# Six padding writes of a decoder kernel: two blocks of three, or one behind each group's loads

## The diff under test

The helper `fill` now issues one of the six writes (half `h`, unit `u`) and not the three of a half. The loop over groups calls it once behind the loads of each of groups 1 to 6, in the order (0,0), (0,1), (0,2), (1,0), (1,1), (1,2); before, it called it behind the loads of groups 2 and 5 for three writes each. Bytes, destinations and waits are the same.

```diff
-FILL_0 = 2
-FILL_1 = 5
...
-            def fill(h):
+            def fill(h, u):
                 sp.wait_ge(s["consts"], CONSTS)
                 rows = hrows[h].rearrange("(m u p) r -> u p m r", u=FU, p=P)
-                for u in range(FU):
-                    sp.dma_start(rows[u], spread(pad[:, u, :], 1, FT // FU)).then_inc(s["zfill"], 16)
+                sp.dma_start(rows[u], spread(pad[:, u, :], 1, FT // FU)).then_inc(s["zfill"], 16)
 
             for g in range(1, NG):
                 if g + 1 < NG:
                     load_xT(g + 1)
                 for e in splits(g):
                     load_expert(e)
                 load_c(g)
-                if g == FILL_0:
-                    fill(0)
-                if g == FILL_1:
-                    fill(1)
+                if g <= HALVES * FU:
+                    fill(*divmod(g - 1, FU))
```

## The program it belongs to

```python
x = x + attn(layernorm(x), k, v)              # gelu(scores / norm * sqrt(1024)) @ v, bank of 1024
x = x + xattn(layernorm(x), ctx, ctx, ...)    # softmax attention, 77 context tokens
h = rms_weight * rms(layernorm(x))            # 4096 rows of 128
top_w, top_i = top_k(softmax(h @ gate_w.T), 2)
a, g = h @ w1[e].T, h @ w3[e].T               # for each expert e, 448 wide
out = sum over the two chosen e of top_w * ((silu(a) * g) @ w2[e].T)
x = x + out
```

## Where the time went without the edit

| | before |
|---|---|
| time, median of 3 (lowest to highest) | 481.11 us (479.27 to 482.01) |
| profiled execution: time / span | 481.85 us / 480.0 us |
| TensorE busy | 391.3 us, 82% of the span |
| VectorE / ScalarE / GpSimd busy | 277.4 / 224.3 / 219.6 us |
| granted TensorE clock, mean | 0.911 |
| HBM read / written | 22.08 MB / 16.59 MB |
| chain that ended last | PE 51%, POOL 20%, DVE 9%, DMA 8%, issue 8% |

### Its profile

How to read it: one execution, slowest core, us unless ns; L and a number is a source line. 1 busy time by engine, 2 the same in 40 slices (tenths; PEclk the granted TensorE clock), 3 DMA queues, 4 the chain that set the end, 5 groups by cost and what they waited for, 6 DMA issues and landing times.

```text
span 480.0 us, 8968 instructions
## 1 busy us (share of the span) xinstructions
PE 391.3 (82%) x2322; PEld 319.0 (66%) x2323; DVE 277.4 (58%) x895; ACT 224.3 (47%) x481; POOL 219.6 (46%) x222
## 2 busy tenths in 40 slices
PE   4589997199999885880796899999999999999800
PEld 3456565176767653660685799888899999999700
DVE  0433146036454754152368988767788888888635
ACT  1234577066676463551363355454455555555500
POOL 1031454042423138674121677677733368873332
PEclk9679999599999997986597999999999999999965
DMA  8710329912194001111010222222221432113252
GB/s 245 214 59 1 92 59 210 174 32 77 58 181 83 2 30 45 45 39 50 13 27 23 60 76 82 66 72 83 71 58 50 136 104 88 49 55 94 71 186 88
DMA packets 44025, 38.99 MB, mean 81 GB/s; under 512 B 5248, under 2 KB 37888, under 8 KB 44000
## 3 DMA queue, kind: packets, MB, share of 16 engines
q1 hardware_dynamic: 39456, 29.34, 26.1%
q0 software_dynamic: 4544, 9.35, 5.4%
HBM read 22.08 MB, written 16.59 MB: 81 GB/s over the span
## 4 chain that ended last, share of the span: by engine, by line
PE 51%; POOL 20%; DVE 9%; DMA 8%; issue 8%; ACT 2%; SPq 0%; DVEq 0%; POOLq 0%; ACTq 0%
PE s L386 19%; POOL hrows L1186 12%; PE o_acc L403 8%; POOL yrows L1226 5%; PE gb L593 5%; DMA xT_s<-xT 3%; PE gb L595 2%; DVE xa L1087 2%; PE tb L590 2%; PE ab L590 2%; PE vb L590 1%; DMA hrows<-hk,pos 1%; PE gb L412 1%; POOL scales L1125 1%; PE vb L468 1%
## 5 line engine op out<-in xcount | busy, mean ns | idle before, releaser
L1226 POOL DMA_INDIRECT yrows<-ysb,target x78 | 75.5, 967 | 88.3 <-DVE ysb L1046 79.4
L593 PE MATMUL gb<-w,turned_hi 112*128 x312 | 98.9, 364 | 1.4 <-DVE ysb L1046 1.4
L1186 POOL DMA_INDIRECT hrows<-hk,pos x64 | 61.9, 967 | 31.2 <-issue 30.3
L644 ACT ACTIVATE shared<-s 128x512 f32<-128x512 f32 x64 | 37.7, 597 | 77.8 <-PE s L386 77.8
L386 PE MATMUL s<-w_hi,hT_hi 128*128 x156 | 69.2, 444 | 1.1 <-DVE hT_lo L1034 1.0
L403 PE MATMUL o_acc<-shared,vN_s 128*128 128x512 f32 x128 | 69.2, 632 | 1.0 <-ACT shared L644 1.0
L595 PE MATMUL gb<-w,turned_lo 112*128 x312 | 69.6, 223 | 0.0
L593 PEld LDWEIGHTS gb<-w,turned_hi 112*128 112x128 f32 x312 | 62.2, 199 | 6.6 <-issue 1.9
L595 PEld LDWEIGHTS gb<-w,turned_lo 112*128 112x128 f32 x312 | 60.0, 192 | 0.0
L386 PE MATMUL s<-w_hi,hT_lo 128*128 x156 | 58.3, 374 | 0.0
L386 PE MATMUL s<-w_lo,hT_hi 128*128 x156 | 57.9, 371 | 0.0
(11 more groups left out here) (177 smaller groups left out, 822.1 us busy)
## 6 DMA issues: line engine op xcount, KB each, us to landing
hrows<-silu SPq DMA_DIRECT2D x6, 838.5 KB, 14.3
hrow<-hrows SPq DMA_DIRECT2D x78, 64.5 KB
hk<-yrows SPq DMA_DIRECT2D x8, 512.0 KB, 4.0
w_raw<-w13T SPq DMA_DIRECT2D x8, 448.0 KB, 3.7
xT_s<-xT SPq DMA_DIRECT2D x8, 256.0 KB, 7.6
out<-xa SPq DMA_DIRECT2D x8, 256.0 KB, 2.3
w_raw<-w2T SPq DMA_DIRECT2D x8, 224.0 KB, 4.3
yrows<-ysb,target POOLq DMA_INDIRECT x78
```

The source lines that it names most:

```text
L593: nc.tensor.matmul(gbank[:, 0:2 * P], aT_hi[:, u, c, :], w2_2[:, bass.ds(at_c, 2 * P)], start=(c == 0), stop=False)
L644: nc.scalar.activation(gated[:, c % 2, :], sbank[c % 2][:], ACT.Gelu).then_inc(s["gelu_done"], 1)
L1186: G.indirect_dma_start(hrows[h], bass.IndirectOffsetOnAxis(pos[k][:, t:t + 1], 0), hk_rows[:, t, :], None).then_inc(scattered[h][k], 16)
L1226: G.indirect_dma_start(yrows[m // FT], bass.IndirectOffsetOnAxis(target[:, m:m + 1], 0), ysb[:, m % FU, :], None).then_inc(y_free[m % FU], 16)
```

## Timing with the edit

The edit saved 2.7% of the run time.

| | before | after |
|---|---|---|
| time, median (lowest to highest) of 4 runs | 480.69 us (479.27 to 482.01) | 466.44 us (466.36 to 470.54) |
| ratio, 95% interval | | 0.9725 [0.9665, 0.9785] |
| profiled execution: time / span | 481.85 / 480.0 us | 466.53 / 464.7 us |
| TensorE busy | 391.3 us | 388.5 us |
| granted clock, mean | 0.911 | 0.93 |

At the medians the kernel is 14.3 us faster; the ratio of 0.9725 puts the gain at 2.75%, and its interval at 2.2 to 3.4%. The forecast was 469.5 us, 3.1 us above the measured median, and a gain of 11.6 us, 2.6 us less than came.

A forecast was written before the change was run, and what follows sets the result against it. The loss was TensorE's wait for group 4's xT load behind three writes: 12.95 + 1.4 = 14.3 us, less new waits of 2 and 0.7 us, gives 11.6 us; 481.1 - 11.6 = 469.5 us, between 465.5 and 474 us.

The forecast's parts named there:

- The cause of the gain: TensorE's 12.95 us idle before group 4's gram product, its xT load queued behind three writes, would be won.
- The restart of the clock: The stretch behind that idle ran 21.46 us at clock 0.92, the next 20.10 us at 1.00: 1.4 us.
- The second block is free: TensorE waits for no other xT load in the trace, so splitting the second three writes brings nothing.
- All of the gain reaches the end: What follows is a TensorE and GpSimd chain that only starts earlier, so all 11.6 us should reach the end.
- The cost of the new waits: One write ahead of each xT load of groups 3 and 4 adds waits of about 2 us and 0.7 us.
- The other side: One write holding the queue 14.3 us makes groups 3, 4 wait 8, 7 us, about 485 us; slower chance 0.03.

## Review

### Why the prediction was right, and where its sizes were off

**The cause of the gain (right).** The main cause is the place of one load in the queue: the xT slice of group 4 stood behind three padding writes of 838.5 KB, and TensorE idled 12.95 us for it. After the change it stands behind one write, and the wait is 0.92 us. The forecast named this wait and took it as the only one to be won. A second set of runs was made on one chip, in which the kernel before took 484 us. There, moving the unsplit block one group later, so that this load went ahead of it, removed the wait too and gained 10.7 us, against 11.5 us for the full change. So it is what stands ahead of this load that counts, and not that the block is in one piece; splitting only shortens what each load may find ahead of it. The Trainium skill, page "DMA: Bandwidth & Descriptors", section "Queues, rings and completion order", says that a DMA engine takes its descriptors in ring order and that the semaphore increment by which a DMA tells its end lands only after every earlier write of that engine. The traces agree: the three xT loads right behind a single write landed 8.3 to 8.8 us after their issue, 0.16 to 0.26 us after that write, and the one behind three landed 14.08 us after its issue, 0.35 us after the last of them. No run tells the two halves of the rule apart.

**The restart of the clock (right).** The forecast put 1.4 us on the slower clock after the long wait. The stretch between the gram products of groups 4 and 5 went from 21.30 us at a granted clock of 0.92 to 19.75 us at 1.00, 1.55 us less, and the gram product itself from 2.05 to 1.13 us. The two stretches compare like with like: in both, ScalarE had worked ahead during a wait of TensorE for the xT load.

**The second block is free (right).** The forecast gave the second block of three nothing. With it alone split, and the first block left as it was, the ratio to the kernel before was 0.9985 [0.9968, 1.0002], so it is worth at most 0.3%.

**All of the gain reaches the end (right).** From the gram product of group 5 on both traces take the same, 364.42 and 364.48 us. In the second set of runs this rest took 365.3 to 366.4 us in the five traces without a long wait just before it, so differences of up to 1 us arise there by themselves.

**The cost of the new waits (mis-sized).** The forecast charged 2 us for group 3 and 0.7 us for group 4, because each xT load still has one write ahead of it. The waits came, of 1.94 and 0.92 us. That they fitted so well is in part luck. The forecast let a write land after 7.3 us, the quickest of six, and the load about 2 us behind it; in the trace the writes took 8.74 and 9.10 us and the loads followed 0.26 and 0.16 us behind, so that two errors made up for each other. The step that failed is the next one: the sum took the 2.7 us of waiting as 2.7 us lost. The three stretches in which the writes act shortened by 12.95 us, and with 12.95 us of wait and 1.55 us of restart gone that leaves 1.55 us as the cost of the 2.86 us of new waits. Two traces of a kernel without any wait for xT (each write put behind the xT load that it held up) agree: 58.78 and 59.33 us from the gram product of group 2 to that of group 5, against 60.63 us in the changed kernel.

The rows show where the rest went. The stretch from group 2 to 3 grew by 1.78 us, nearly the whole wait. The next one, each trace without its own wait at the end, took 19.91 us after the change and 21.06 us before, 1.15 us less, as ScalarE had worked ahead in the wait. Its first gelu of that iteration (`shared<-s`) stands behind a table load, four exponentials and a second table load; before, it began 2.88 us after the start of the gram product of group 3 (60.27 us), and after, 0.76 us (59.64 us):

```profile
63.15 1.08 ACT L644 ACTIVATE shared<-s 128x512 f32<-128x512 f32 x2
```

```profile
60.40 0.60 ACT L639 ACTIVATE shared<-s 128x512 f32<-128x512 f32 x1
```

In three traces without a wait before group 3 this gelu began 2.87 us after the gram product, and the stretch that follows took 20.89 to 20.90 us. That ScalarE is the reason is read from these rows; no run changed it alone. And the gain stands only while the clock stays up: in the second set of runs the changed kernel waited 3.40 and 2.10 us, ran at a granted clock of 0.93 and 0.92 behind these waits, and lost 7.3 us from group 2 to group 5 to the kernel without waits, more than the 5.5 us of waiting.

**The start (no term, and not shown to be the change's).** Of the 15.3 us by which the two profiled spans differ, 2.41 us lie ahead of the gram product of group 2, about 11 us before the first write is issued; no order on any queue differs before 49 us. The forecast had no term for them. With them the 14.3 us that it hung on the block, less the 1.55 us of the new waits, become 15.2 us. The medians differ by about 1 us less than the spans, and how much of a start is in them is not known.

The 2.41 us go with the clock. Four transposes (`tb`) ran at half clock before the change and at full clock after it:

```profile
32.73 1.09 PE L380 MATMUL tb<-ident,hn 128*128 128x128 f32 x4 [1.99 <-DVE hn L814]
```

```profile
31.95 0.63 PE L375 MATMUL tb<-ident,hn 128*128 128x128 f32 x4 [1.99 <-DVE hn L809]
```

Two stretches before the change, around the start of those transposes (columns: span, busy time and instructions of the five engines, granted clock, DMA share, GB/s):

```profile
25.90:32.70 6.80, 4.84 (x22) 3.14 (x21) 3.46 (x8) 3.04 (x5) 3.31 (x2) 1.00 0.00 0
32.70:36.10 3.40, 3.37 (x8) 2.25 (x9) 0.69 (x1) 0.58 (x1) 0.00 (x0) 0.50 0.69 207
```

From the four transposes ahead of these (at 17.20 us before, 17.63 us after) to the gram product of group 2 the trace before took 24.80 us, the trace after 21.96 us, and the six traces of the second set 21.63 to 22.25 us. Two of those six are of kernels whose instructions up to there are the same as before the change: 22.12 and 22.15 us. So a start without this loss needs no change of the kernel. The six do differ in when they reach the gram product of group 2: 38.95 and 39.56 us in the two in which the first write stands behind the loads of group 1, 40.60 to 41.20 us in the four others. But that difference is there at the earlier transposes (17.32 and 17.81 us against 18.45 to 18.95 us), which the trace before reached first of all, at 17.20 us. Nothing shows that the 2.41 us are the change's; the likelier reading is the luck of the executions that were profiled.

**The other side.** The forecast's way to a worse time was that one write holds the queue as long as the median of six did, 14.3 us. That median belonged to writes behind writes of their own block; issued alone, their median was 8.0 us. Still, this is the direction in which the second set of runs moved the change: there a single write landed after 8.1 to 10.5 us, the two new waits were 3.40 and 2.10 us, and both gram products behind them ran at half clock or near it. Putting each write behind the xT load that it held up removed both waits and was 4.8 us faster than the change on the same chip, 467.6 us against 472.4 us.

### What to carry to other kernels

Look at what stands ahead of a load in its queue before you look at the size of anything: a large write whose result is wanted much later belongs behind the next load that an engine will wait for. Here moving the block of three behind the one load that mattered won 10.7 us, cutting it in pieces 11.5 us, and doing both, each piece behind its load, 16.3 us. When you price a new wait on the busiest engine, look at what the engine that releases it next was doing, for it may fill the gap. Price waits of a few us with a margin: the same two waits of the same kernel were 2.9 us in sum in one trace and 5.5 us, with the clock lost as well, in another. And before you credit a change with a difference between two traces, look whether it begins ahead of the first instruction that the change moves.

### What the runs showed of the hardware

- The same write, of 838.5 KB in rows of 516 bytes, landed after 7.1 to 9.1 us in the trace of the result and after 8.1 to 10.5 us in a second trace of the same kernel. Three issued back to back had all landed 20.9 us after the block began in the trace before the change, and after 23.6 us in two traces of the second set of runs. The kernel before took 480.7 us in the first set and 484.1 and 484.0 us in the second.
- A load is held by the write ahead of it in its queue. An xT load of 256 KB landed 4.60 us after its issue with no write ahead, and 8.52 us after it behind one write.
- A DMA can hold the queue that issues it. A write or load took 0.43 us to issue with little ahead of it; three writes took 7.17 us, and the xT load behind them 4.30 us. Behind a single write the load took 2.33 and 2.26 us.
- After a wait of 1.94 us TensorE's gram product took 1.13 us and the granted clock of the stretch stayed at 1.00, that is 2.4 GHz; after waits of 3.11, 3.40 and 3.53 us it took 2.04 to 2.05 us, near twice its 1.05 us, the level of 1.2 GHz. After one of 2.10 us it took 1.86 us. So what the wait costs does not grow evenly with its length.
- The granted clock differs between executions where the instructions do not. In the trace before the change it was 0.70 from 20 to 30 us and 0.83 from 30 to 40 us; in two kernels that issue the same instructions up to there, run in the second set, it was 0.74 and 0.75, then 1.00. The Trainium skill, page "TensorE: Matmul & The Clock Gate", section "What's actually happening", says that the same kernel runs a different number of its first matmuls at the lower clock from one run to the next. The traces agree: in the six of the second set, made on one chip and with the same instructions up to there, the same four early products (`s<-hk,centre`, begun between 9 and 10 us) took from 1.88 to 3.17 us.
